# A plain first pair, reordered steady pairs and rearranged narrow layers in an eight-core stack of cross attentions

## What was changed

First pair: keys, queries and values of pair 0 are plain float32 matmuls on the unsplit weights, context and normed rows, so three parts of block 0 are no longer split. The value shifts of pairs 0 and 1 come from a 1-partition load that a matmul with ones spreads, in place of two broadcast loads of 256 KB. The order of the first loads changes, and GpSimd splits the low halves of blocks 1 and 2 with no wait for the first normed columns. Steady pairs: scores stand ahead of the last pair's attended product. Layer norms: one half of the turned columns goes to another PSUM bank, and VectorE takes it while ScalarE takes the other. Narrow layers: the value-bias products of L3 leave each attention's end, are made once inside L1 and added to the bias rows by GpSimd; units of work, the adds of biases, banks and identity products of L1 to L3 stand in another order.

```diff
-HIGH_FIRST = (0, 0), (0, 1), (0, 2), (1, 0), (0, 3), (1, 1), (1, 2), (1, 3)
-LOW_FIRST = (0, 0), (0, 1), (0, 2), (1, 1), (1, 2), (1, 3)
+HIGH_FIRST = (1, 0), (1, 1), (1, 2), (0, 3), (1, 3)
+LOW_FIRST = (1, 0), (1, 1), (1, 2), (0, 3)
...
+def share_tile_columns(core, dve, m, t):
+
+    dve.wait_ge(core.turned, NT * m + t + 1)
+    own, at = slice(t * P, (t + 1) * P), GAIN_OF[m] * CH + 1
+    dve.tensor_scalar(core.whole[:, 1, own], second_turned(core, m, t), col(core, "gain", at), col(core, "shift", at),
+                      ALU.mult, ALU.add).then_inc(core.whole_done if t == NT - 1 else core.tile_done, 1)
...
+    def spread_first_shifts(pe):
+
+        pe.wait_ge(ones_done, 1)
+        pe.wait_ge(first_shift_done, 1)
+        pe.matmul(bank(core, BANK_C), ones[:], first_shift[:].rearrange("p s n -> p (s n)"), start=True, stop=True).then_inc(shifts_made, 1)
...
     def gpsimd(pool):
+        first_differences(pool)
         invert(core, pool, LN1)
-        shift_values(pool, 0)
-        pool.wait_ge(core.h_lo_done, CH * (SPLIT_OF[TURN_LN1] + 1))
-        pool.wait_ge(core.w_lo_done, PARTS - 1)
-        for w, i in ((1, 1), (1, 2), (0, 3), (1, 3)):
+        for w, i in LOW_FIRST:
             split_low_part(core, pool, w, i)
-        for s in range(ALL_PAIRS):
+        for i in range(PARTS - 1):
+            split_low_part(core, pool, FIRST, i)
+        shift_values(pool, FIRST)
+        split_low_part(core, pool, 1, PARTS - 1)
+        split_low_part(core, pool, FIRST, PARTS - 1)
+        for s in range(FIRST, ALL_PAIRS):
...
+    def first_keys(pe):
+
+        pe.wait_ge(core.first_in[0][0], 16)
+        pe.wait_ge(core.ctx_in, 16)
+        wk = whole_part(core, 0, 0, "p (h c d) -> p h c d", h=HP, c=CH)
+        for h in range(HP):
+            for ch in range(CH):
+                last = pe.matmul(bank(core, BANK_K)[:, h * TOK:(h + 1) * TOK], wk[:, h, ch, :], core.ctx_cols[:, ch, :], start=ch == 0, stop=ch == CH - 1)
+        last.then_inc(k_made, 1)
...
             if s == 0:
                 pe.wait_ge(zeroed, 1)
-                for i in range(12):
-                    pe.matmul(bank(core, BANK_T)[:, 0:P], weight_t[0][:, 0, 0], weight_t[0][:, 0, 0], start=True, stop=True)
-                keys(pe, 0)
+                zeros(pe, 13)
+                first_keys(pe)
+                spread_first_shifts(pe)
+                first_values(pe, 0)
                 pe.wait_ge(core.small_in, 32)
-                turn_norm(core, pe, TURN_LN1)
-                values(pe, 0)
-                queries(pe, 0)
+                for t in range(NT):
+                    turn_norm_tile(core, pe, TURN_LN1, t)
+                first_values(pe, 1)
+                first_queries(pe)
                 keys(pe, 1)
                 scores(pe, 0)
             elif s == 1:
                 queries(pe, s)
                 values(pe, s)
+                scores(pe, s)
                 turn_weights(pe, s - 1)
+                keys(pe, s + 1)
+                attend(pe, s - 1)
...
                 queries(pe, s)
                 turn_weights(pe, s - 1)
                 values(pe, s)
+                scores(pe, s)
                 attend(pe, s - 1)
-                scores(pe, s)
-                if s > 1:
-                    output(pe, s - 2)
+                output(pe, s - 2)
...
-        def value_bias(t):
-
-            wo = whole_part(core, L3_BLOCK + n, 3, "p (c n) -> p c n", c=CH)
-            for ch in range(CH):
-                pe.matmul(bank(core, BANKS_O[t])[:, 0:D], col(core, "l3_bv", n * CH + ch).to_broadcast([P, P]), wo[:, ch, :], start=ch == 0, stop=False)
...
-        for u in range(UNITS):
-            if 0 < u < UNITS - 1:
-                turn_weights(u + 1)
-            if u == HALVES:
-                turn_rows(0)
-            attend(u)
-        value_bias(0)
-        output(0)
-        pe.wait_ge(t_done, (n + 1) * UNITS)
-        value_bias(1)
-        turn_rows(1)
-        stay_warm(core, pe, BANKS_T[0], 3)
-        output(1)
...
+        attend(0)
+        turn_weights(2)
+        attend(1)
+        if n == 0:
+            pe.wait_ge(masked, UNITS)
+            stay_warm(core, pe, BANKS_T[1], 4)
+            turn_rows(0)
+        turn_weights(3)
+        if n == 0:
+            output(0)
+            attend(2)
+            attend(3)
+            stay_warm(core, pe, BANKS_T[1], 8)
             turn_norm_tile(core, pe, TURN_LN4, 0)
+            turn_rows(1)
             await_first_tile(core, pe, TURN_LN4)
             queries_tensor(pe, 0)
+            output(1)
+        else:
+            turn_rows(0)
+            attend(2)
+            attend(3)
+            output(0)
+            turn_rows(1)
+            output(1)
```

More of the change, by code:

```diff
@@ L128, in __init__ @@
         self.w_hi_done, self.w_lo_done = sem("w_hi_done"), sem("w_lo_done")
-        self.apart_done = {(0, 3): sem("w_lo_done0_3"), (1, 0): sem("w_lo_done1_0")}
+        self.apart_done = {(1, 3): sem("w_lo_done1_3")}
+        self.first_whole, self.first_hi = ([sem(f"first_{x}{c}") for c in range(CH)] for x in ("whole", "hi"))
         self.raw_used = {}
+        self.first_used = []
         self.freed = {}
@@ L193, in fetch_block @@
     elif before >= 0:
-        if before < FIRST:
+        if before == 0:
+            for made in core.first_used:
+                sp.wait_ge(made, 1)
+            await_low(core, sp, before, PARTS - 1)
+        elif before < FIRST:
             for i in range(PARTS):
@@ L304, in turn_tile, with normalise_x_tile, second_turned, turn_norm_tile @@
     last.then_inc(core.turned, 1)
+def normalise_x_tile(core, dve, n, t):
+    normalise_tile(core, dve, n, t, core.x, core.rows, core.rows_done)
+def second_turned(core, m, t):
+    own = slice(t * P, (t + 1) * P)
+    return bank(core, SECOND_TURN[m])[:, own] if (m, t) in SHARED else turned_bank(core)[:, 1, own]
+def turn_norm_tile(core, pe, m, t):
+    pe.wait_ge(core.rows_done, NT * GAIN_OF[m] + t + 1)
+    own = slice(t * P, (t + 1) * P)
+    for c, target in enumerate((turned_bank(core)[:, 0, own], second_turned(core, m, t))):
+        last = pe.transpose(target, core.rows[:, t, c * P:(c + 1) * P], core.ident[:])
+    last.then_inc(core.turned, 1)
 def turn(core, pe, m, source, ready, tiles_before):
@@ L311, in turn @@
         turn_tile(core, pe, source, t)
[L314 to L320, removed]
 def stay_warm(core, pe, at, times):
@@ L516, in gpsimd @@
             if boundary(s) and s > 0:
+                invert_tile(core, pool, LN2, 0)
+                pool.wait_ge(core.rows_done, NT * GAIN_OF[TURN_LN2] + 1)
                 split_low_part(core, pool, s + 2, 0)
-                for t in range(NT):
-                    invert_tile(core, pool, LN2, t)
+                invert_tile(core, pool, LN2, 1)
                 pool.wait_ge(core.h_lo_done, CH * (SPLIT_OF[TURN_LN2] + 1))
@@ L522, in gpsimd, with first_queries, first_values, zeros @@
                 add_bias(core, pool, 2 * NT, "bo2")
+    def first_keys(pe):
[6 more added lines that the diff above has]
+        last.then_inc(k_made, 1)
+    def first_queries(pe):
+        pe.wait_ge(core.first_in[0][1], 16)
+        for c in range(CH):
+            pe.wait_ge(core.first_whole[c], 1)
+        wq = whole_part(core, 0, 1, "p (h c d) -> p h c d", h=HP, c=CH)
+        for h in range(HP):
+            for ch in range(CH):
+                last = pe.matmul(bank(core, BANK_Q)[:, h * TOK:(h + 1) * TOK], wq[:, h, ch, :], core.whole[:, ch, :], start=ch == 0, stop=ch == CH - 1)
+        last.then_inc(q_made, 1)
+    def first_values(pe, b):
+        pe.wait_ge(core.first_in[0][2], 16)
+        wv = whole_part(core, 0, 2, "p (c n) -> p c n", c=CH)
+        for ch in range(CH):
+            last = pe.matmul(bank(core, BANK_V)[:, b * HP * HD:(b + 1) * HP * HD], core.ctx_cols[:, ch, b * P:(b + 1) * P], wv[:, ch, :],
+                             start=ch == 0, stop=ch == CH - 1)
+        if b == HB - 1:
+            last.then_inc(v_made, 1)
+    def zeros(pe, times):
+        for _ in range(times):
+            pe.matmul(bank(core, BANK_T)[:, 0:P], weight_t[0][:, 0, 0], weight_t[0][:, 0, 0], start=True, stop=True)
     def keys(pe, s):
         await_part(core, pe, s, 0)
-        if s > 0:
-            pe.wait_ge(k_done, s)
-        else:
+        pe.wait_ge(k_done, s)
+        if s == 1:
             pe.wait_ge(core.set_up, CONTEXT_SPLIT)
@@ L751, in scalar @@
                 continue
-            if s not in (2, PAIRS + 3):
+            if s != PAIRS + 3:
                 exponents(act, s - 1)
@@ L769, in scalar @@
         take_weights(act, ALL_PAIRS - 1)
+        for i in range(2):
+            split_high(core, act, MLP0_BLOCK + 1, i)
         take_attended(act, ALL_PAIRS - 1)
@@ L1529, in queries_tensor, with value_rows_tensor, value_rows_scalar, add_value_rows @@
         last.then_inc(q_made, 1)
+    def value_rows_tensor(pe):
+        for n in range(2):
+            await_block(core, pe, L3_BLOCK + n)
```

(118 more changed lines are left out.)

373 lines of the change are left out of this document (224 added, 149 removed).

## The computation

```python
# L0: two wide cross attentions (16 heads of 128, one bias key and value each), then an MLP
x = x + cross_attention(layer_norm(x), ctx, ...)   # softmax(q k / sqrt(128)) v, 256 -> 2048 -> 256
x = x + cross_attention(layer_norm(x), ctx, ...)
x = x + gelu(layer_norm(x) @ w_fc1 + b_fc1) @ w_fc2 + b_fc2
# L1: grouped attention, 32 heads of 8 with 8 key heads, layer norm on the sum
x = layer_norm(gqa(x, ctx) + x)
# L2: attention between channels of instance-normed x and ctx
x = conv(softmax(Mn(inorm(x)) . Mm(inorm(ctx))) ...) + x
# L3: masked self attention, masked cross attention (16 heads of 16), MLP (1024 wide)
x = x + self_attention(layer_norm(x)); x = x + cross_attention(layer_norm(x), ctx); x = x + mlp(layer_norm(x))
```

## The kernel as it stood

| what | value |
|---|---|
| time, median of 3 runs | 282.99 us (282.71 to 284.61) |
| profiled execution, its own time | 282.39 us |
| its span, slowest core (core 2) | 280.6 us |
| TensorE busy | 257.2 us (92%) |
| VectorE, ScalarE, GpSimd busy | 163.9, 148.2, 149.5 us |
| chain that ended last | PE 70%, DVE 13%, POOL 6%, ACT 4% |

### One profiled run, no edit

One profiled execution on the slowest core, in us unless ns is written; L12 is line 12 of the kernel. 1 busy time (PEld: TensorE's weight loads), 2 busy tenths in 40 slices (PEclk: granted clock), 3 DMA queues, 4 the chain that ended last, 5 costly groups with the idle time before them and its releaser, 6 DMA issues.

```text
span 280.6 us, 5945 instructions; the slowest of 8 cores (277.0 to 280.6 us)
## 1 busy us (share of the span) xinstructions
PE 257.2 (92%) x2316; PEld 234.0 (83%) x2316; DVE 163.9 (58%) x370; ACT 148.2 (53%) x329; POOL 149.5 (53%) x145
## 2 busy tenths in 40 slices
PE   7497999999997999999997999899989799889996
PEld 7486999999997889999987988699768678777895
DVE  2755555455456456455464794784674783594542
ACT  1355856656772477656645534473253682474431
POOL 0129987997774767787751692471110353648300
PEclk9779999999999999999999999999999999999999
DMA  6883995965775225543233030000300000400001
GB/s 101 251 302 97 311 301 179 216 224 207 228 230 190 86 103 192 184 155 111 99 114 128 2 149 0 2 1 4 133 16 2 0 2 2 149 2 0 4 0 37
DMA packets 8378, 31.69 MB, mean 113 GB/s; under 512 B 928, under 2 KB 1568, under 8 KB 5664
## 3 DMA queue, kind: packets, MB, share of 16 engines
q1 hardware_dynamic: 8064, 30.97, 33.8%
q10 hardware_dynamic: 288, 0.36, 1.1%
HBM read 31.07 MB, written 0.26 MB: 112 GB/s over the span
## 4 chain that ended last, share of the span: by engine, by line
PE 70%; DVE 13%; POOL 6%; ACT 4%; issue 3%; DMA 3%; SPq 0%; DVEq 0%; POOLq 0%; ACTq 0%
PE ps L96 14%; PE ps L97 12%; PE ps L98 12%; PE ps L595 6%; POOL w_lo L219 4%; PE ps L326 3%; DMA raw<-in_weights 3%; PE ps L575 3%; DVE score L1742 3%; PE ps L1088 2%; DVE narrow_top L1744 2%; DVE score L1734 2%; PE ps L1079 2%; PE ps L1629 1%; PE ps L1635 1%
## 5 line engine op out<-in xcount | busy, mean ns | idle before, releaser
L219 POOL TENSOR_TENSOR w_lo<-raw,w_hi 128x512 fp32r<-128x512 f32 x76 | 97.4, 1299 | 31.3 <-ACT w_hi L213 27.6
L213 ACT ACTIVATE w_hi<-raw 128x512 fp32r<-128x512 f32 x80 | 47.2, 627 | 2.4 <-DMA raw<-in_weights 2.0
L326 PE MATMUL ps<-ident 128*128 128x128 f32 x252 | 33.2, 278 | 0.0
L326 PEld LDWEIGHTS ps<-ident 128*128 128x128 f32 x252 | 30.4, 192 | 1.0 <-issue 0.7
L96 PE MATMUL ps<-h_hi,w_hi 128*128 128x256 f32 x96 | 28.0, 291 | 1.5 <-POOL w_lo L219 0.9
L278 POOL TENSOR_TENSOR rstd<-spread,minus_half 128x1 f32<-128x1 f32 x14 | 8.3, 592 | 39.3 <-DVE spread L258 39.3
L98 PE MATMUL ps<-h_hi,w_lo 128*128 128x256 f32 x96 | 27.3, 284 | 0.0
L97 PE MATMUL ps<-h_lo,w_hi 128*128 128x256 f32 x96 | 27.2, 283 | 0.0
L686 ACT ACTIVATE q<-ps,cols 128x256 f32<-128x256 f32 x32 | 13.4, 470 | 22.3 <-PE ps L98 22.3
L819 DVE SCALAR_TENSOR_TENSOR c_lo<-ps,cols,c_hi 128x256 fp32r<-128x256 f32 x32 | 14.0, 478 | 18.3 <-ACT c_hi L710 18.3
L814 DVE TENSOR_TENSOR v<-ps,value_shift 128x512 f32<-128x512 f32 x16 | 11.1, 691 | 22.8 <-PE ps L98 20.9
(11 more groups left out here) (174 smaller groups left out, 672.8 us busy)
## 6 DMA issues: line engine op xcount, KB each, us to landing
raw<-in_weights SPq DMA_DIRECT2D x21, 1024.0 KB, 5.3
values_raw<-in_value_rows SPq DMA_DIRECT2D x16, 256.0 KB, 6.5
raw<-in_weights SPq DMA_DIRECT2D x7, 256.0 KB, 8.6
row<-in_row SPq DMA_DIRECT2D x1, 512.0 KB, 8.9
row<-in_row SPq DMA_DIRECT2D x1, 384.0 KB, 7.8
row<-in_row SPq DMA_DIRECT2D x1, 288.0 KB, 6.2
raw<-in_weights ACTq DMA_DIRECT2D x1, 256.0 KB, 7.8
ctx_cols<-in_ctx_cols SPq DMA_DIRECT2D x1, 256.0 KB, 6.8
```

What stands on the lines that cost most here:

```text
L213: act.activation(core.w[w % RING][0][:, i, :], core.raw[w % RAW][:, i, :], ACT.Copy).then_inc(core.w_hi_done, 1)
L219: engine.tensor_tensor(lo[:, i, :], core.raw[w % RAW][:, i, :], hi[:, i, :].bitcast(F32), ALU.subtract).then_inc(core.apart_done.get((w, i ...
L326: pe.matmul(bank(core, at)[:, 0:P], core.ident[:], core.ident[:], start=True, stop=True)
```

## Timing with the edit

Faster: a run takes 3.2% less time than it did.

The changed kernel takes 273.9 us (median of 4 runs, 273.65 to 276.29), against 283.34 us for the kernel before in the same job. The ratio of the runs is 0.968, with a 95% interval of 0.9616 to 0.9745: 3.2% faster, about 9.4 us.

What follows compares the result with a forecast made beforehand. The bound was taken to differ by stage: a chain through GpSimd in the opening, TensorE in the steady pairs. Terms 6 + 0 + 1 + 4 + 2 + 1 = 14 us gave 269, taken as 270 us, range 264.5 to 275.5.

Steps and rivals of the forecast that it cites:

- L1 and L2: Narrow layers L1 and L2: the change gives perhaps 1 us there.
- Value bias: Ends of L3's attentions: without the two value-bias products each ends about 2 us sooner, 4 us for both.
- The first tile of the cross attention under other work: L3, first output to cross scores, 7.6 us: first tile's norm and queries go under other work, 2 us more.
- Opening: Up to the third pair's keys: GpSimd splits some 5 us sooner, pair 0's plain products save TensorE 1.6 us; 6 us kept.
- Steady pairs: Steady pairs, TensorE busy 20.00 of 20 us: moving the scores changes no work there, about 0.
- Norms of the wide layers: Norms between the stages: VectorE and ScalarE each take half of the columns, perhaps 1 us in all.
- The way to the other side: Narrow layers' clock falls to 0.66 for some 20 us, about 10 us; opening's weights not landed, no gain; near 285 us.

## Afterwards

### Why the prediction was right, and which steps of it missed

The time of 273.9 us lay in the range of 264.5 to 275.5 us and the kernel was faster, as forecast; but of the 13 us forecast 9.4 came, and most terms were off. That the total came so near is in part luck: a term that was 3.7 us too small stood against terms that were 1.5 to 2.4 us too large.

**Main cause.** The gain is made in the narrow layers L1 to L3: 6.1 of the 9.7 us between the median cores of the two profiled executions. With the code of those layers put back, their stages returned to their old lengths, 48.04 and 46.81 us instead of 43.39 and 45.37, and the kernel took 285.79 us, no faster than before (1.9 us of that from clears of GpSimd that then stood beside the first MLP; its profiled execution also reached that MLP 2.3 us later than the changed kernel's, in the first loads and landings). The wide stages gave the rest: the median core reached the first MLP at 153.7 us instead of 156.7, by a gain in the opening that the steady pairs in part gave back. The forecast had 7 us for these layers, so the sum was near, but its parts were not.

**L1 and L2, forecast 1 us: missed, 4.65 us with the start of L3.** This is the largest term of all. The step "L1 and L2 give perhaps 1" took these layers as they stood. The lead grows there in three parts, by points at which both kernels have done the same work (median core, from the turn of x for L1): L1's second output product begins at 25.97 us instead of 27.10, 1.1 us sooner; the turn of the weights of L2's second tile at 38.48 instead of 40.33, 0.7 us more; L3's first scores at 43.39 instead of 48.04, 2.8 us more. The chain before, from L2's first attended product to L3's first scores:

```profile
207.08 1.02 PE ps L1349 x8
208.10 1.93 PE ps L1494 x8
210.03 1.78 PE ps L326 x16
211.81 0.45 PE ps L1342 x4
...
214.87 1.34 PE ps L326 x12
216.21 1.80 PE ps L1509 x16
```

3.7 us of keys for L3's cross attention (L1494) and identity products stood ahead of the turn of L2's second tile. Most of that filled a wait, and did not make one, as VectorE's timeline shows:

```profile
209.77 0.62 DVE L1417 TENSOR_SCALAR channel<-channel,l_inverse 128x256 f32<-128x256 f32 x2
```

These are the first weights that the turn takes. They were ready at 210.39, and TensorE came for them at 211.65, so about 1.3 us of the 3.7 held the chain. Behind the turn and its attended products come 3.1 us of identity products and of L3's own keys and queries (L1509): there TensorE was busy, and what it did could have stood earlier. The same stretch after:

```profile
207.43 0.66 PE ps L1488 x4
208.08 0.91 PE ps L1662 x8
209.00 0.44 PE ps L1488 x4
209.43 0.89 PE ps L1662 x8
210.32 1.02 PE ps L1495 x8
211.34 1.06 PE ps L1674 x4
212.41 0.64 PE ps L1762 x31
```

L3's keys and queries (L1662) stand between the turns (L1488), in time that the turned weights need to come back from ScalarE. Put back behind L2's attended products, they cost 1.89 us of stage and about 2.1 us of time. So 1.9 of the 2.8 us behind the second tile's turn are shown by a run. The other 0.9 us there and the 1.8 us ahead of it go with the moved cross keys, the dropped identity products and L1's earlier outputs, but no run undid those alone.

**Value bias, forecast 4 us: missed in size, 1.9 us.** The products had stood on the path at 0.86 to 1.06 us each, as read. With them put back into the changed kernel the time rose by 2.0 us and the stage by 1.88: 1.50 us up to the cross attention's first scores, 0.38 behind them. The step took it that what leaves TensorE's chain leaves the time. In the cross attention the end passed to GpSimd, where the norm's reciprocal root waited behind 8.3 us of weight splits (six parts; before, four parts stood there and the root waited for VectorE).

**The first tile of the cross attention under other work, forecast 2 us: 0.4 us, and more than that lost behind it.** Up to the cross attention's first scores L3 went from 23.03 to 21.17 us. Of these 1.86 us the value bias is worth 1.50, so the first tile's norm and queries under other work gave about 0.4. From there to the last MLP L3 grew from 23.79 to 24.20 us, though two pairs of value-bias products, worth 0.38, had left it: by subtraction the new order there cost about 0.8 us. The splits of the last MLP's weights in front of the norm on GpSimd are part of it: the root's operand was ready at 251.77, and GpSimd came to it 0.9 us later. No run moved the splits alone.

**Opening, forecast 6 us: missed, 4.5 us in that execution and near 3.5 by the other runs.** The third pair's keys did come sooner, at 21.1 us instead of 26.4 on the median core. The step that failed was to read the whole lead off that point: before, pair 0's attended product (1.1 us) was done by then, and after it is not. At the first output product, where both kernels have done the same work, the median core stands at 28.5 us instead of 33.0; in the six other kernels that were run with this opening (one of them with one split moved) it stood between 29.1 and 29.9. GpSimd does split sooner, from 12.2 us on instead of 17.9 on the median core. But the wait was not read rightly: the forecast had GpSimd idle because it waits for the normed columns. Before, on core 2:

```profile
15.87 0.43 DVE L366 TENSOR_TENSOR h_lo<-whole,h_hi 128x256 fp32r<-128x256 f32 x1
18.77 0.84 ACT L686 ACTIVATE q<-ps,cols 128x256 f32<-128x256 f32 x2 [2.85 <-PE ps L98]
19.50 1.67 ACT L213 ACTIVATE w_hi<-raw 128x512 fp32r<-128x512 f32 x3
20.30 5.19 POOL L219 TENSOR_TENSOR w_lo<-raw,w_hi 128x512 fp32r<-128x512 f32 x4 [4.95 <-ACT w_hi L213]
```

The normed columns' low half (h_lo) was done at 16.30. For 4 us more GpSimd waited for a high half of weights (w_hi) that ScalarE had queued behind its copy of pair 0's queries. After, on core 2, ScalarE had nothing queued in front of the first high half but a wait for its landing, and GpSimd begins at 14.06. What the opening's parts give singly stays open: no run put back the late splitting, the split products of pair 0 or the order of the loads alone. A rival also stands. The granted clock in the second 10 us was 0.66 to 0.88 on four cores before (and 0.83 on a fifth in the third 10 us), and 1.00 on all eight after. The three cores before that kept it at 1.00 came to the first output product at 30.6 to 31.3 us, the other five at 33.0 to 34.5. So up to some 2 of the 4.5 us may be the clock's, unless those cores were late by their loads and the clock fell for that; the runs don't tell.

**Steady pairs, forecast 0: missed, 1.5 us lost.** The step was that moving the scores changes no work where TensorE is the limit. A pair went from 7.80 to 7.90 us and the stretch from the third output product to the first MLP from 108.18 to 109.24 us, though the wide norms in it became shorter. With the old order put back the pair took 7.81 us and the stretch 107.71, 1.5 us less. VectorE takes the low half of the last pair's attended columns before this pair's softmax, so early scores bring the softmax nothing, while the attended product, now 0.6 us later, delays both; the 0.6 us that TensorE had to spare at the turn of the weights are gone, and it waits. With the softmax put ahead of those columns in eight pairs such a pair took 7.60 us, which shows both the cause and that the order has something to give. Neither run differs in its time from the changed kernel beyond the noise (273.53 and 273.87 us against 273.9); over the cores of four executions each, the median span of a core was 269.65 us with the old order and 268.5 us with the softmax first, against 269.9 us.

**Norms of the wide layers, forecast 1 us: about right.** The steady order put back leaves that stretch 0.5 us shorter than before, and the first MLP's stage is 0.58 us shorter; no run put the norms alone back.

**The way to the other side**, a clock of 0.66 for some 20 us of the narrow layers and an opening that gives nothing, did not come. A small part of it did. In the two profiled executions with the old narrow layers no core's granted clock fell within L3. In the five with the changed ones as they stand or with one reorder undone it fell on six of forty cores near the end of L3, and each lost 1.6 us; with the value-bias products back it fell on none of eight. On one of them it was 0.51 from 249 to 252 us, near the lower level of 1.2 GHz, after a stretch (240 to 248 us) in which TensorE was busy for 6.52 of 8 us. The changed kernel's own profiled execution had none.

What stays open is how much the opening is worth in the time of the slowest core. Between runs of kernels with the changed opening, the median core reached pair 0's scores anywhere from 16.0 to 17.3 us and single cores from 14.8 to 19.6, and that spread is as large as the effects of the steady pairs. The kernel before has one profiled execution, so its 33.0 us have no spread of their own.

### What to carry to other kernels

Compare two kernels at points where both have done the same work, and by stage on every core; the first touch of a later pair isn't such a point. Where TensorE is busy for all of a stage, ask what its in-order neighbours have queued in front of the result that it will want next: a reorder on TensorE pays only if VectorE and ScalarE are reordered with it. A stretch full of filler products and of work for later layers looks like a busy engine, and a chain can be shortened there; how much shows only when the start of the next needed product is set against the end of what it waits for. What an idle engine waits for is read the same way, from what ended last before it went on: here a high half of weights queued behind a copy on ScalarE, and not the columns that the code also waits for.

### What the runs showed of the hardware that was not expected

- A group of eight small matmuls took 0.92 us to the start of the next group when a product with 256 columns followed, and 1.09 us when the 64-column scores followed. The order of groups alone was worth 0.2 us a pair (7.60 against 7.80 us).
- VectorE's cast of 128x512 from SBUF to SBUF takes 0.42 us. Beside GpSimd's add of the biases it took 1.18 us, beside the add and two wide clears 3.07 us, and both times it ended 0.28 us after GpSimd's last wide instruction. The Trainium skill, "SBUF — State Buffer", section "Who interferes with whom", calls the port pair that the two engines share an exclusive lock, under which the second to issue waits for the first in full. Beside the add alone the trace agrees: the cast began 0.39 us after the add, and ended behind it. In the other case the cast (from 158.70 us) waited beyond the add (to 159.59) through two clears that began only at 159.53 and later.
- The landing of weights in the first 40 us differs by core and by run. With the same opening and block 4 asked for at 26.4 us (core 0, block 5 at 27.6), the stage from the first output product to the third took from 15.7 to 17.5 us on single cores, and 19.5 us on one core whose granted clock was also 0.51 from 36 to 39 us. It took 15.6 us on every core of the kernel before, which asked for block 4 at 24 us (core 0) and for block 5 at 30.7, and 15.5 to 16.0 us with block 4 asked for at 20.1 us.
